# A layer with causal attention and a complex linear layer on eight cores: attention steps of two heads by two key tiles

## The chip, the cores and the metric

One Trainium2 chip, eight cores. Each core runs the same program on four of the 32 sequences; nothing passes between cores. The metric is device time in microseconds of the slowest core, the median of the runs.

## What is computed

The reference, cut to what matters (B = 32, T = 2048, D = 1024, H = 16 heads):

```python
xn = _layernorm(x, axis=-1)
# attention: q and k of a head are six numbers, an exterior product of two 4-vectors
L_q = exterior((xn @ W1_q.T).reshape(B, T, H, 4), (xn @ W2_q.T).reshape(B, T, H, 4))
L_k = exterior((xn @ W1_k.T).reshape(B, T, H, 4), (xn @ W2_k.T).reshape(B, T, H, 4))
scores = einsum('bqhc,bkhc->bhqk', L_q, L_k @ _J6.T) * 6 ** -0.5
attn = softmax(where(causal, scores, -inf), axis=-1)
v = (xn @ W_v.T + b_v).reshape(B, T, H, 64)
a = einsum('bhqk,bkhd->bqhd', attn, v).reshape(B, T, D) @ W_out.T + b_out
# the other branch: weights unfolded from small factors G1, G2; xr, xi are the halves of xn
f = concat([xr @ Wr.T - xi @ Wi.T + bias_real, xr @ Wi.T + xi @ Wr.T + bias_imag])
return x + a + f
```

`exterior` takes the six products p1[i] p2[j] - p1[j] p2[i] and divides by their norm.

## The kernel before

A core has 64 tiles of 128 tokens, in 16 chunks of four tiles (512 tokens); a sequence is four chunks, and w = 0 to 3 is a chunk's place in it. While the attention of chunk c runs, TensorE also gets "units": for chunk c + 1 two q,k units (`qk_unit`, 8 passes) and eight V units (`v_unit`, 8 passes), for chunk c - 1 eight output units (`out_unit`, 16 passes, both branches). A pass is four matmuls of 32 columns each in four column tiles of the array, 512 columns moving (`by_columns`). All units write the one PSUM bank F and are evicted by the DVE (VectorE); the next unit waits for that.

Attention goes by four groups g of four heads and by key tiles kt, 4w + 4 of them; one (g, kt) is a step. `scores` puts the four heads' scores (6 features each, one row tile of the array per head) into the four banks of S, and ScalarE takes exp into one of three buffers ex. At w = 2 and 3, on all but the last two key tiles, a step's scores and exponentials go by two pairs of heads, so that S is refilled by halves; else all four banks go at once. `mask` (DVE) zeroes the part above the diagonal in the last four key tiles. `sums`, two steps later, accumulates over kt: OA and OB (two halves of the 64 V columns) and DN (the denominators, with a stationary of ones), each a bank, with the group's four heads in the four column tiles. At a group's end `reciprocals` (ScalarE, Ln and Exp) and `normalize` (DVE, two multiplies into oT) empty the three banks; the next group's first `sums` waits for that.

The order of everything is written out by the program's own loop: per step scores, sums of the step before last, and then as many passes of units as `quotas` gives it by rough costs of ScalarE and TensorE; one piece of background work (layernorm of chunk c + 2, the exterior products) follows each eviction on the DVE. Each engine works off its queue in that order. SP issues the loads of x, the DMA transposes and the stores; POOL (GpSimd) adds outb to the residual tiles xb and at the start unfolds the weights wr, wi (`ffn_weights`).

Ahead of the first chunk stand: all loads, the layernorm and transposes (on TensorE) of tiles 0 to 3, two q,k units each followed by its exterior products and transposes, eight V units, tiles 4 to 7. Behind the last chunk stand its eight output units.

## Time and profile before

| | us |
|---|---|
| median of 3 runs (1905.21 to 1913.3) | 1909.33 |
| span of the profiled execution, slowest of 8 cores (core 5) | 1912.6 |
| spans of the other seven cores | 1883.5 to 1907.1 |
| busy: TensorE matmuls, ScalarE, VectorE, GpSimd | 1613.9, 1200.9, 693.3, 246.5 |
| first exponential of chunk 0 begins | 117.3 |
| last exponential of chunk 15 ends | 1868.9 |

The profiled execution is one run with the hardware profiler; its span stands 3.3 us above the median. Busy time of TensorE is a union of matmuls whose ends are modelled, so 100% of it is not TensorE's peak. An idle engine costs nothing unless it is the one that others wait for, which is why the rows further down are cut by chunk: each kind of chunk has another limit.

### The profile page before, as it was taken

The page shows a single profiled execution, that of the slowest core. Times are in us where ns is not written, and L with a number is a line of the kernel's source. Part 1 is how long each engine was busy: PE and PEld are TensorE (multiplying, and loading weights), DVE is VectorE, ACT ScalarE, POOL GpSimd, SP SyncE. Part 2 cuts the span into 40 slices and gives each one's busy share as a digit, 9 for nine tenths or more (in the row PEclk, how much of TensorE's full clock was granted, in tenths as well). Part 3 has the DMA queues.
Part 4 walks back from the last instruction along what each step waited for, and adds up shares of the span by engine and source line. Part 5 has one row for each costly group of instructions (what it writes and reads, how often), then busy time and mean ns, then how long its engine had stood idle before and what let it go on. Part 6 is the DMA issues. An engine that isn't in the chain of part 4 may idle for free.

```text
span 1912.6 us, 57310 instructions; the slowest of 8 cores (1883.5 to 1912.6 us)
## 1 busy us (share of the span) xinstructions
PE 1613.9 (84%) x24704; PEld 632.8 (33%) x24704; DVE 693.3 (36%) x1323; ACT 1200.9 (63%) x1361; POOL 246.5 (13%) x199
## 2 busy tenths in 40 slices
PE   1456788899988888999988888999988889989997
PEld 0222333333334433333334433333334333332223
DVE  2555533322335543332335543332235543221011
ACT  1133567778863567778863566768873556768770
POOL 4830111010011111010011110110010111100001
PEclk9888999999999999999999999999999999998769
DMA  9023142122134442222224432232124431210002
GB/s 185 16 68 100 52 117 62 51 79 51 55 75 129 101 106 62 63 78 51 51 79 109 108 102 63 64 93 51 51 79 100 113 75 46 61 46 23 23 23 89
DMA packets 158487, 141.19 MB, mean 74 GB/s; under 512 B 128160, under 2 KB 132384, under 8 KB 158240
## 3 DMA queue, kind: packets, MB, share of 16 engines
q1 hardware_dynamic: 153856, 132.75, 26.4%
q0 software_dynamic: 4384, 4.78, 1.7%
q8 instruction: 199, 3.26, 0.7%
q14 instruction: 48, 0.39, 0.1%
HBM read 78.32 MB, written 33.55 MB: 58 GB/s over the span
## 4 chain that ended last, share of the span: by engine, by line
PE 65%; ACT 14%; DVE 10%; issue 7%; SPq 2%; DMA 1%; DVEq 0%; ACTq 0%
PE F L280 35%; PE S L536 13%; ACT ex L544 11%; PE OA L572 7%; PE DN L572 5%; PE OB L572 5%; DVE oT L593 3%; DVE xb L453 1%; DVE vt L413 1%; ACT rden L585 1%; ACT rden L583 1%; DMA xst<-x 1%; DVE qks L299 1%; SPq L185 1%; DVE xnb L223 1%
## 5 line engine op out<-in xcount | busy, mean ns | idle before, releaser
L544 ACT ACTIVATE ex<-S 128x1024 bf16<-128x1024 f32 (+3 forms) x1024 | 1075.5, 1077 | 513.5 <-PE S L536 502.3
L536 PE MATMUL S<-fq,fk 6*128 6x512 bf16 (+3 forms) x2560 | 385.7, 362 | 61.4 <-ACT ex L544 49.7
L426 POOL TENSOR_TENSOR xb<-xb,outb 128x512 f32<-128x512 f32 x128 | 166.8, 1324 | 1621.9 <-DMA xb<-x 1545.7
L280 PE MATMUL F<-wv,xnT 128*32 128x512 bf16 x4096 | 270.9, 400 | 40.6 <-DVE qks L300 16.4
L572 PE MATMUL OA<-ex,vt 128*32 128x512 bf16 (+3 forms) x2560 | 242.9, 369 | 71.3 <-DVE oT L593 65.7
L280 PE MATMUL F<-wo,oT 128*32 128x512 bf16 x4096 | 280.1, 385 | 3.0 <-DVE oT L593 3.0
L536 PEld LDWEIGHTS S<-fq,fk 6*128 6x128 bf16 x2560 | 102.0, 91 | 471.0 <-issue 466.9
L572 PE MATMUL OB<-ex,vt 128*32 128x512 bf16 (+3 forms) x2560 | 239.3, 362 | 0.0
L572 PE MATMUL DN<-ex,ones 128*32 128x512 bf16 (+3 forms) x2560 | 238.6, 361 | 0.0
L453 DVE TENSOR_TENSOR xb<-F,xb 128x512 f32<-128x512 f32 x128 | 88.4, 690 | 378.7 <-PE F L280 229.5
L554 DVE TENSOR_TENSOR ex<-ex,tri 128x512 bf16<-128x512 bf16 x256 | 108.2, 433 | 307.8 <-ACT ex L544 307.2
L413 DVE CAST vt<-F 128x512 bf16<-128x512 f32 x128 | 88.4, 691 | 235.8 <-PE F L280 170.3
L280 PEld LDWEIGHTS F<-wv,xnT 128*32 128x32 bf16 x4096 | 110.3, 100 | 163.8 <-issue 91.4
L280 PE MATMUL F<-wr,xnT 128*32 128x512 bf16 x2048 | 142.7, 389 | 18.1 <-DVE vt L413 10.5
L280 PEld LDWEIGHTS F<-wo,oT 128*32 128x32 bf16 x4096 | 103.2, 97 | 114.1 <-issue 39.6
L572 PEld LDWEIGHTS OA<-ex,vt 128*32 128x32 bf16 x2560 | 68.3, 93 | 197.7 <-issue 181.4
L593 DVE TENSOR_TENSOR oT<-OA,rden 128x512 bf16<-128x512 f32 x64 | 44.1, 690 | 130.1 <-ACT rden L585 130.0
L572 PEld LDWEIGHTS DN<-ex,ones 128*32 128x32 bf16 x2560 | 71.5, 100 | 57.5 <-issue 9.5
L280 PE MATMUL F<-wi,xnT 128*32 128x512 bf16 x1024 | 72.2, 395 | 12.6 <-DVE vt L413 7.5
L280 PE MATMUL F<-wqk,xnT 128*32 128x256 bf16 x2048 | 70.6, 285 | 7.1 <-DVE vt L413 3.5
L280 PEld LDWEIGHTS F<-wr,xnT 128*32 128x32 bf16 x2048 | 50.7, 97 | 77.5 <-issue 45.8
L280 PE MATMUL F<-wn,xnT 128*32 128x512 bf16 x1024 | 73.9, 385 | 0.0
(61 smaller groups left out, 847.8 us busy)
## 6 DMA issues: line engine op xcount, KB each, us to landing
xst<-x SPq DMA_DIRECT2D x64, 512.0 KB, 4.4
xb<-x SPq DMA_DIRECT2D x64, 512.0 KB, 3.6
y<-xb SPq DMA_DIRECT2D x64, 512.0 KB, 2.9
wv<-wvT POOLq DMA_DIRECT2D x4, 512.0 KB, 22.1
wo<-woP POOLq DMA_DIRECT2D x4, 512.0 KB, 32.9
fq<-fpad SPq DMA_TRANSPOSE x60, 2.5
fk<-fpad SPq DMA_TRANSPOSE x60, 2.5
xnT<-xnb SPq DMA_TRANSPOSE x56, 3.5
```

Source lines behind the costliest of these rows:

```text
L185: d_g2.inc(SY.dma_start(fview(G1O + (ri * 4 + j) * 128, [[1, 128]]), dview(g1_d[ri], j * 8 * 128, [[128, 8], [0, 16], [1, 128]])), 16)
L223: x_used[s] = vS.inc(VE.tensor_scalar(xnb[u][:], xst[s][:], q[:, 12:13], q[:, 15:16], OP.subtract, OP.mult))
L280: ins = TE.matmul(F[32 * j:32 * j + 32, lo:hi], stationary[:, 32 * j:32 * j + 32], moving, start=start, stop=stop, tile_position=(0, 32 * j))
L299: vS.inc(VE.tensor_copy(view(qks, 0, [[96, 8], [1, 64]]), view(F, 0, [[64, 8], [1, 64]])))
L413: v_in[t, half] = vS.inc(VE.tensor_copy(vt[:, o:o + 512], F[:]))
L426: gS.inc(GE.tensor_tensor(xb[s][:, h * 512:(h + 1) * 512], xb[s][:, h * 512:(h + 1) * 512], outb[:, h * 512:(h + 1) * 512], OP.add))
L453: n = vS.inc(VE.tensor_tensor(xb[s][:, cols], F[:], xb[s][:, cols], OP.add))
L536: ins = TE.matmul(S[:, m * 512 + off:(m + 1) * 512], fk[32 * m:32 * m + 6, o:o + 128], fq[c % 2][32 * m:32 * m + 6, g * 512 + off:(g + 1) ...
L544: n = sS.inc(SE.activation(view(ex[i % 3], m0 * 512 + off, dims), view(S, m0 * 512 + off, dims), AF.Exp, scale=SCALE))
L554: return (vS, vS.inc(VE.tensor_tensor(blk, blk, view(tri, 0, [[0, 4], [1, 128]]), OP.mult)))
L572: ins = TE.matmul(acc[32 * m:32 * m + 32, off:512], ones[:, 0:32] if part == 2 else vt[:, o:o + 32], e[:, m * 512 + off:(m + 1) * 512], st ...
L593: vS.inc(VE.tensor_tensor(oT[c % 2][:, o:o + 512], acc[:], rden[:], OP.mult))
```

## The change

Attention now goes by head pairs hp (eight a chunk) and pairs j of key tiles (2w + 2): a step is two heads by two key tiles, still four matmuls of scores, one in each row tile (`r` = 2 x head + tile). For that the features are laid out anew: a key block of 32 rows holds its head's six features in eight of them and zeros in the rest, and the query block (four heads in 32 rows) is copied into all four row tiles. `scale` issues six multiplies and a copy for three multiplies, and three DMA transposes for four.

S has five banks. Three banks take r = 0 to 2 and are read by one exponential; r = 3 goes to bank 0 or, at w > 0 in turn, to bank 4, and is read by a second one. The next step's scores wait for the exponential of the three banks and for the one of their own alternate bank, two steps back. At w = 0 only bank 0 alternates, and bank 4 is a second bank for units (`take_bank`).

OA and OB become one bank O (two heads, two halves, in four column tiles); DN holds each head's sums by even and odd key tile apart. At a pair's end `raw_sums` (DVE) adds the two parts of DN into SBUF and copies O out, four instructions on 64 partitions; `reciprocals` and `normalize` run once for two pairs, `normalize` on POOL as one instruction, except in the first and the last chunk. The first sums of a pair come behind the step's units (`pull`). At the end, and before chunk 0, units rotate over four banks.

First loads: tiles 0 to 3 of x go first, the V weights wait for tile 3, tiles 4 to 7 (into other buffers) for half of these, and wo and seven of the eight weight blocks of POOL come behind the first exterior products. The buffers xst are two for three.

The core of the diff:

```diff
         S = ps("S", 2560)
-        OA = ps("OA", 512)
-        OB = ps("OB", 512)
+        O = ps("O", 512)
+        bank_at = [(F, 0), (S, 2048), (O, 0), (DN, 0)]
+        def take_bank():
+            k = ring[0][turn[0] % len(ring[0])]
+            turn[0] += 1
+            vS.wait(TE, bank_free[k])
+            if k == 1:
+                sS.wait(TE, alt_free[1])
+            return k
...
+        for t in range(4):
+            load_x(t)
...
+        d_x[3].wait(GE, 16)
...
+        d_wv[0].wait(SY, 32)
+        for t in range(4, 8):
+            load_x(t)
...
+            sS.wait(TE, max(s3_free[0], alt_free[alt]))
+            if alt:
+                vS.wait(TE, bank_free[1])
...
+            for r in range(4):
+                off = off1 if r == 3 else off0
+                col = 2048 * alt if r == 3 else 512 * (r + 1)
...
+                ins = TE.matmul(S[:, col + off:col + 512], fk[32 * r:32 * r + 32, o:o + 128],
+                                fq[c % 2][32 * r:32 * r + 32, q + off:q + 512],
+                                start=True, stop=True, tile_position=(32 * r, 0))
...
+            s3_free[0] = sS.inc(SE.activation(view(ex[i % 3], off0, [[512, 3], [1, 512 - off0]]),
+                                              view(S, 512 + off0, [[512, 3], [1, 512 - off0]]),
+                                              AF.Exp, scale=SCALE))
+            alt_free[alt] = sS.inc(SE.activation(ex[i % 3][:, 1536 + off1:2048],
+                                                 S[:, 2048 * alt + off1:2048 * alt + 512],
+                                                 AF.Exp, scale=SCALE))
...
+            if first:
+                vS.wait(TE, bank_free[3])
+            for m, r in enumerate((0, 2, 1, 3) if hp % 2 == 0 else (1, 3, 0, 2)):
+                lo = off[r % 2]
+                ins = TE.matmul(DN[32 * m:32 * m + 32, lo:512], ones[:, 0:32], e[:, r * 512 + lo:(r + 1) * 512],
+                                start=first, stop=last, tile_position=(0, 32 * m))
...
+            if first:
+                vS.wait(TE, bank_free[2])
+            for par in range(2):
+                lo = off[par]
...
+                    ins = TE.matmul(O[32 * m:32 * m + 32, lo:512], vt[:, o:o + 32],
+                                    e[:, r * 512 + lo:(r + 1) * 512],
+                                    start=(first and par == 0), stop=(last and par == 1),
+                                    tile_position=(0, 32 * m))
...
+        def raw_sums(c, hp, dn, om):
+            base, other = 64 * (hp % 2), 64 - 64 * (hp % 2)
+            half = slice(base, base + 64)
+            wait_for(VE, group_free[0])
+            tS.wait(VE, dn)
...
+            vS.inc(VE.tensor_copy(den[half, lo:512], DN[other:other + 64, lo:512]))
+            vS.wait(VE, vS.n)
+            bank_free[3] = vS.inc(VE.tensor_tensor(den[half, :], DN[half, :], den[half, :], OP.add))
+            tS.wait(VE, om)
+            for part in range(2):
+                bank_free[2] = vS.inc(VE.tensor_copy(oraw[half, part * 512:part * 512 + 512],
+                                                     O[64 * part:64 * part + 64, :]))
...
+            eng, own = (VE, vS) if c == 0 or c == NC - 1 else (GE, gS)
+            sS.wait(eng, r)
...
+            ins = eng.tensor_tensor(view(oT[c % 2], g * 1024, [[512, 2], [1, 512]]),
+                                    view(oraw, 0, [[512, 2], [1, 512]]), view(den, 0, [[0, 2], [1, 512]]), OP.mult)
...
+                scores(i, c, hp, j)
+                p = pend.popleft() if len(pend) == 2 else None
+                target += quota[k]
+                step_ends()
+                if p is not None and p[3] > 0:
+                    sums(*p)
+                    if p[3] == 2 * (p[1] % NCH) + 1:
+                        step_ends()
...
+                pull(units, state, min(target, 15.0) if w == 0 and k == 0 else target)
+                if p is not None and p[3] == 0:
+                    sums(*p)
```

`step_ends` moves the oldest open end on by one stage (`raw_sums`, then for every second pair `reciprocals`, `normalize`), so these stages lie a step apart.

What the change moves, at three places. First TensorE in an unmasked step of w = 2 or 3; L536 and L577 are scores, L572, L611 and L622 sums, L280 and L316 units. Before:

```order
L536 MATMUL S<-fq,fk 128x512 [waits sem_s]
L536 MATMUL S<-fq,fk 128x512
L572 MATMUL OA<-ex,vt 32x512 x4
L572 MATMUL OB<-ex,vt 32x512 x4
L572 MATMUL DN<-ex,ones 32x512 x4
L536 MATMUL S<-fq,fk 128x512 [waits sem_s]
L536 MATMUL S<-fq,fk 128x512
L280 MATMUL F<-wo,oT 32x512 x12
```

And now:

```order
L577 MATMUL S<-fq,fk 128x512 [waits sem_s]
L577 MATMUL S<-fq,fk 128x512 x3
L611 MATMUL DN<-ex,ones 32x512 x4
L622 MATMUL O<-ex,vt 32x512 x8
L316 MATMUL F<-wv,xnT 32x512 x8
```

The second slot of scores between sums and units is gone; the number of matmuls of a step is the same.

Second the DVE at w = 0, in the first steps of chunk 4, between an eviction of V (vt) and one of an output unit (xb). Before, a group's end is the two L593:

```order
L593 TENSOR_TENSOR oT<-OA,rden 128x512 [waits sem_s]
L593 TENSOR_TENSOR oT<-OB,rden 128x512
L413 CAST vt<-F 128x512 [waits sem_t]
L339 TENSOR_REDUCE n<-ub 128x64 [waits sem_v]
L342 TENSOR_SCALAR n<-n 128x64 [waits sem_v]
L554 TENSOR_TENSOR ex<-ex,tri 128x4x128
L453 TENSOR_TENSOR xb<-F,xb 128x512 [waits sem_t,sem_g]
```

Now a pair's end, L642 to L647, stands there, and its first row waits for POOL's multiply of the group before (sem_g):

```order
L454 CAST vt<-F 128x512 [waits sem_t]
L376 TENSOR_REDUCE n<-ub 128x64 [waits sem_v]
L379 TENSOR_SCALAR n<-n 128x64 [waits sem_v]
L595 TENSOR_TENSOR ex<-ex,tri 128x2x2x128 [waits sem_s] x2
L642 COPY den<-DN 64x512 [waits sem_g,sem_t]
L644 TENSOR_TENSOR den<-DN,den 64x512 [waits sem_v]
L647 COPY oraw<-O 64x512 [waits sem_t]
L647 COPY oraw<-O 64x512
L495 TENSOR_TENSOR xb<-F,xb 128x512 [waits sem_t]
```

Four instructions per pair have taken the place of two per group of two pairs, and the eviction of the next unit stands behind them.

Third TensorE at the start, from the first q,k unit (wqk) over the transposes of the features (fpad) to the first V unit. Before:

```order
L280 MATMUL F<-wqk,xnT 32x256 [waits sem_wqk]
L280 MATMUL F<-wqk,xnT 32x256 x63
L239 MATMUL S<-tri,fpad 128x128 [waits sem_v,sem_s]
L239 MATMUL S<-tri,fpad 128x128 x7
L239 MATMUL S<-tri,fpad 128x128 [waits sem_s]
L239 MATMUL S<-tri,fpad 128x128 x7
L280 MATMUL F<-wqk,xnT 32x256 x64
```

And now:

```order
L316 MATMUL F<-wqk,xnT 32x256 [waits sem_wqk]
L316 MATMUL F<-wqk,xnT 32x256 x63
L316 MATMUL S<-wqk,xnT 32x256 [waits sem_s]
L316 MATMUL S<-wqk,xnT 32x256 x31
L316 MATMUL S<-wqk,xnT 32x256 [waits sem_s]
L316 MATMUL S<-wqk,xnT 32x256 x31
L273 MATMUL S<-tri,fpad 128x128 [waits sem_v]
L273 MATMUL S<-tri,fpad 128x128 x15
```

The second unit's matmuls stand ahead of the first one's transposes, in another bank.

## Rows read from the trace of the kernel before

**Rows 1.** Windows by chunk: stretch, length; busy PE, PEld, DVE, ACT, POOL; clock, DMA.
```profile
117.30:185.40 68.10, 47.30 (x656) 20.34 (x652) 36.38 (x78) 26.01 (x34) 0.00 (x0) 0.81 0.30 78
...
553.90:625.80 71.90, 60.02 (x1160) 30.43 (x1156) 41.86 (x83) 27.20 (x37) 10.49 (x8) 1.00 0.41 110
625.80:716.80 91.00, 76.93 (x1412) 34.70 (x1407) 41.36 (x83) 56.80 (x52) 10.35 (x8) 1.00 0.40 102
...
1153.70:1278.40 124.70, 113.89 (x1672) 41.41 (x1668) 41.62 (x83) 91.19 (x109) 10.47 (x8) 0.96 0.27 69
1278.40:1423.40 145.00, 134.49 (x1930) 45.99 (x1926) 40.70 (x83) 121.62 (x141) 10.62 (x8) 1.00 0.24 60
...
1712.60:1868.90 156.30, 147.03 (x1526) 40.77 (x1522) 16.91 (x32) 118.17 (x128) 9.99 (x8) 0.76 0.08 28
1868.90:1912.60 43.70, 30.95 (x549) 15.31 (x540) 7.84 (x12) 1.23 (x2) 7.53 (x6) 0.99 0.27 97
```

**Rows 2.** Waits of TensorE in a chunk of w = 2: total, times, longest, us.
```profile
PE OA L572 <- DVE oT L593: 4.6, 4, 1.7
```

**Rows 3.** Timeline at w = 3: start, length (us), engine, line, operation, count; idle before.
```profile
1300.11 0.39 PE L536 MATMUL S<-fq,fk 6*128 6x512 bf16 x2
...
1300.43 0.40 PE L572 MATMUL OA<-ex,vt 128*32 128x512 bf16 x4
...
1301.19 0.39 PE L536 MATMUL S<-fq,fk 6*128 6x512 bf16 x2
...
1301.51 0.62 PE L280 MATMUL F<-wo,oT 128*32 128x512 bf16 x8
...
1302.06 0.39 PE L536 MATMUL S<-fq,fk 6*128 6x512 bf16 x2
```

**Rows 4.** Timeline at w = 1, a step without pairs.
```profile
651.33 1.88 ACT L544 ACTIVATE ex<-S 128x2048 bf16<-128x2048 f32 x1 [0.65 <-PE S L536]
...
660.51 0.39 PE L536 MATMUL S<-fq,fk 6*128 6x512 bf16 x4
...
660.84 0.40 PE L572 MATMUL OA<-ex,vt 128*32 128x512 bf16 x4
```

**Rows 5.** Groups by shape, exponentials: busy us, mean ns, idle before and its releasers.
```profile
L544 ACT ACTIVATE ex<-S 128x1024 bf16<-128x1024 f32 x768 | 760.0, 1023 | 245.4 <-PE S L536 234.4
...
L544 ACT ACTIVATE ex<-S 128x2048 bf16<-128x2048 f32 x96 | 180.2, 1877 | 127.7 <-PE S L536 127.5 <-issue 0.2
...
L544 ACT ACTIVATE ex<-S 128x1536 bf16<-128x1536 f32 x32 | 46.4, 1450 | 47.5 <-PE S L536 47.5
...
L544 ACT ACTIVATE ex<-S 128x512 bf16<-128x512 f32 x64 | 38.2, 597 | 85.2 <-PE S L536 85.2
```

**Rows 6.** Groups by shape, DVE and POOL.
```profile
L426 POOL TENSOR_TENSOR xb<-xb,outb 128x512 f32<-128x512 f32 x128 | 166.8, 1324 | 1621.9 <-DMA xb<-x 1545.7 <-DVE qks L299 76.1
...
L593 DVE TENSOR_TENSOR oT<-OA,rden 128x512 bf16<-128x512 f32 x64 | 44.1, 690 | 130.1 <-ACT rden L585 130.0
...
L325 DVE TENSOR_TENSOR ub<-qks 128x192 f32<-128x192 f32 x32 | 16.7, 520 | 0.0
```

**Rows 7.** Timeline of the start, before the first exponential.
```profile
10.49 1.01 PE L239 MATMUL S<-tri,xnb 128*128 128x128 bf16 x8 [10.49 <-DVE xnb L223]
...
14.51 1.01 PE L239 MATMUL S<-tri,xnb 128*128 128x128 bf16 x8 [3.01 <-DVE xnb L223]
...
33.37 1.04 POOL L478 TENSOR_TENSOR vt<-vt 128x512 f32<-128x512 f32 x1 [13.45 <-DMA vt<-g2x]
...
37.98 0.69 DVE L206 BATCH_NORM_STATS2 stat<-xst 128x6 f32<-128x512 f32 x1 [23.62 <-DMA xst<-x]
...
45.61 3.60 PE L280 MATMUL F<-wqk,xnT 128*32 128x256 bf16 x64
...
50.74 1.43 DVE L325 TENSOR_TENSOR ub<-qks 128x192 f32<-128x192 f32 x1
...
78.40 3.35 PE L280 MATMUL F<-wv,xnT 128*32 128x512 bf16 x32
```

More of the change, by code:

```diff
@@ L412, in v_unit @@
             o = (t % RING) * 1024 + half * 512
-            v_in[t, half] = vS.inc(VE.tensor_copy(vt[:, o:o + 512], F[:]))
-            evicted(v_in[t, half])
+            v_in[t, half] = vS.inc(VE.tensor_copy(vt[:, o:o + 512], bank(k)))
+            evicted(k, v_in[t, half])
         def load_xb(t):
@@ L599, in build, with ends_of @@
+        def ends_of(c):
+            while ends and ends[0][1] <= c:
+                step_ends()
         ext = deque()
@@ L663, in build @@
             lns.popleft()()
+        while later:
+            later.popleft()()
+        s3_free[0] = alt_free[0] = max(pe_free)
         def chunk_units(c):
@@ L677, in chunk_units @@
             else:
-                units.extend([qk[0], vs.popleft(), vs.popleft()])
+                units.append(qk[0])
+                units.extend(vs.popleft() for _ in range(4 if c % NCH == 0 else 2))
                 while outs:
@@ L764, in build @@
         while pend:
-            finish_sums(pend.popleft())
-        while ends:
-            normalize(*ends.popleft())
-        for t in range(CH):
-            for half in range(2):
-                for _ in out_unit((NC - 1) * CH + t, half):
-                    pass
+            sums(*pend.popleft())
+        ends_of(NC)
+        ring[0] = [0, 1, 2, 3]
+        outs = deque(out_unit((NC - 1) * CH + t, half) for t in range(CH) for half in range(2))
+        begun = deque()
+        while outs or begun:
+            while outs and len(begun) < 4:
+                begun.append(outs.popleft())
+                for _ in range(8):
+                    next(begun[-1])
+            for _ in begun.popleft():
+                pass
             while later:
```

406 lines of the change are left out of this document (207 added, 199 removed).

## The prediction

> **What bounds the kernel now.** I first cut the profiled execution (span 1912.6 us) at the first exponential of each chunk and read each engine's busy time per stretch [rows 1]. The reader should see four kinds of chunk, by w, the chunk's place in its sequence. At w = 2 and 3 TensorE is busy 113.9 of 124.7 and 134.5 of 145.0 us, ScalarE only 91.2 and 121.6: TensorE is the bound, and ScalarE is not far behind. At w = 1 TensorE has 76.9 of 91.0, at w = 0 60.0 of 71.9, and the rest is waiting. The last chunk has fewer TensorE units, yet takes 156.3 us, at a mean granted clock of 0.76 of 2.4 GHz. Ahead of the first chunk lie 117.3 us, behind the last 43.7, of which TensorE works 30.9.
>
> Next I read one wait [rows 2]: in a chunk of w = 2 the four starts of a new group stand 4.6 us behind the DVE's normalizing. Then the inside of a step [rows 3]: with scores by pairs a step has two score slots, 1300.11 to 1300.43 and 1301.19 to 1301.51, 0.32 each, a slot of three sums (0.76), and one of two unit passes (0.55). From 0.76 = 3p + s and 0.55 = 2p + s a pass of four column tiles costs p = 0.21 and a change between scores and the rest s = 0.13. In chunks without pairs four heads' scores take one slot of 0.33 (660.51 to 660.84), but ScalarE then stands 0.65 us from one exponential's end to the next one's start [rows 4]. Durations of single instructions come from the groups by shape [rows 5, 6]; the start of the program from its timeline [rows 7].
>
> **The change, part by part.** The sum is made against 1912.6 us; the median of the runs is 1909.3, so 3.3 come off at the end.
>
> *Scores of four per step at w = 2, 3.* The number of steps and of matmuls stays. Of two slots of 0.32 and the pair's extra change of 0.13 one slot of 0.33 is left: 0.32 + 0.32 + 0.13 - 0.33 = 0.44 us less TensorE per unmasked step, 32 of them at w = 2 and 48 at w = 3. The masked steps lose about 2 us a chunk in the same way. TensorE: 113.9 - 14.1 - 2 = 98 and 134.5 - 21.1 - 2 = 111.
>
> *Exponentials of 1536 and 512.* 1.45 + 0.60 = 2.05 us a step, the same as two of 1.02 and more than the one of 1.88 that w = 0, 1 had [rows 5]. Masked steps grow, since the third bank of the three takes the wider range: per head pair 1536 + 384 and 768 + 128 columns. 384 and 128 are not in the trace; at (1023 - 597)/512 = 0.83 ns a column I estimate 0.49 and 0.28, 768 (between 512 and 1024) 0.81. So 3.03 a pair, 24.2 a chunk. What else ScalarE does in a chunk is read at w = 0: 27.2 busy less four groups' masked steps at 1.88 + 1.45 + 1.02 + 0.60 leaves 7.4. So it needs at w = 2 32 x 2.05 + 24.2 + 7.4 = 97.2 and at w = 3 48 x 2.05 + 31.6 = 130.0. TensorE may refill three banks once the 1536 part is read, while ScalarE works 0.60 on the 512 part: of the gap of 0.65 [rows 4] 0.05 is left, 3 us in 64 steps, if TensorE stands ready.
>
> So w = 3 becomes bound by ScalarE: 130.0 + 3 + some 5 for the ends of eight head pairs (0.6 each) = 138, from 145.0. At w = 2 both engines need 98; with as many waits as now (10.8) 110, from 124.7. The last chunk, with some 3 us of small work less: 135, from 156.3, if the clock stays up.
>
> *Ends of head pairs.* There were 64 ends of groups with two DVE instructions of 0.69 [rows 6], 1.4 us; there are now 128 with four (DN's half copied, the halves added, O's two halves copied out). No 64-partition instruction is in the trace. By the columns each costs 0.69, by the area 0.35; I take 0.69, the row of the same width: 2.8 an end, bounds 1.4 to 2.8. The first sums of the next pair stand behind one pull of units, about a step later (2.1 us or more), and DN is needed before O; so most of the 2.8 is covered, and I leave 0.6 an end. If that cover is gone, see the second rival. Behind these four in the DVE's queue stand evictions, masks and layernorm pieces, on which TensorE's unit banks wait. The multiply moves to POOL, one instruction of 1024 columns, 2 x 1.32 = 2.6 us by [rows 6], four a chunk; the next even pair's copies wait for it, two or more steps later.
>
> *w = 1.* TensorE 78, ScalarE 16 x 2.05 + 31.6 = 64. Fewer waits on scores and accumulators, more on the busier DVE: 90 for 91.0.
>
> *w = 0.* A second unit bank takes away most of the 12 us of waits. But the DVE goes from 41.9 to 41.9 - 5.5 + 8 x 2.8 + 3 (six scalings and a copy for three, twice) = 62, by the lower bound 51, beside 61 on TensorE. Two engines so close in one chain of waits: 70 for 71.9, bounds 65 to 78.
>
> *First loads.* Now tile 3 comes only at 37.98, behind the weights' loads; with x first, tiles follow each other by 14.51 - 10.49 = 4.0 us [rows 7] and the fourth is transposed and evicted by 25. Both q,k units then run without a wait between them, to 31. From 45.61 to 78.40 two units took 32.8, of which 3.6 each are matmuls: 12.8 of DVE, transposes and evictions for one, now 28 + 2 x 12.8 = 53 for the start of the V units, for 78.4. Four V units (8 us), then layernorm and transposes of four tiles at 4.0, and 2: first exponential at 79, for 117.3, minus 38 (bounds 72 and 90).
>
> *Chunk 0 pays for it.* POOL's eight weight blocks ran from 33.37 to before 117.3, at most 10.5 each; seven now start at about 53 and run into chunk 0, where POOL was idle [rows 1]. A DVE instruction of two SBUF inputs took 1.43 us beside POOL, 0.52 on average [rows 6, 7]; some 20 such fall into that stretch, 18 us. DVE: 36.4 - 5.5 + 22 + 4 x 1.4 + 3 = 62, with 18 80. I take 78 for 68.1 (bounds 66 and 82).
>
> Of such neighbours the Trainium skill ("SBUF — State Buffer", the section on its two separate sides) says that a DVE instruction with two SBUF inputs and a GpSimd one exclude each other for a whole instruction. The row above bears that out in direction. By it a mask at w = 0 could wait 2.6 us behind each multiply on POOL, 4 x 2.6 x 3 = 32 us in all; by the row's excess of 0.9 it is 11, within the bounds above.
>
> *End.* Eight units alternate over four banks, without the waits for the one bank; the loads of xb behind each store now show. Of 12.7 us without TensorE I take 6 away.
>
> The sum: start -38, chunk 0 +10, w = 0 3 x -2, w = 1 4 x -1, w = 2 4 x -15, w = 3 3 x -7, last -21, end -6: -146. Chunks of one kind differ by up to 7 us; what I take off is by kind. 1912.6 - 146 - 3.3 = **1763 us**.
>
> **The rivals.**
> 1. *Waits go further down.* If the 64-partition instructions cost near 0.35 and POOL disturbs little, the DVE is at 51 at w = 0: start 73, chunk 0 68, w = 0 65, w = 1 86, w = 2 106, w = 3 136: 6 + 10 + 15 + 16 + 16 + 6 = 69 less, **1694**. For it: TensorE's share is still only 0.83 and 0.85 at w = 0 and 1.
> 2. *The end of each head pair stops TensorE; slower than before.* DN and O are one bank each. If copies begin late (an eviction and two layernorm instructions of the same width ahead, 3 x 0.69) or each takes over a microsecond, the whole chain of 2.8 + 0.2 stands open instead of 0.6: 128 x 2.4 = 307, **2070**. It decides from 146/128 = 1.1 us more an end. For it: the wait of 4.6 us in four ends [rows 2] is just this, and it was 1.15 an end. Against it: the pull between.
> 3. *ScalarE's gap stays; slower too.* If TensorE is still in units when the 1536 part ends, 0.65 a step stays: w = 3 172, w = 2 128, 4 x 34 + 4 x 18 = 208 more, **1971**. It decides from 146/448 = 0.33 us a step (64 and 48 steps, four times). Against it: TensorE needs 111 of 134 us at w = 3.
> 4. *The clock falls.* The last chunk ran at 0.76 on average, the other chunk of w = 3 at 1.00. TensorE's 147.0 us there are about 112 at full clock, 89 after the change; wholly at 1.2 GHz they are 178, above ScalarE's 128: 178 - 135 = 43 more, **1806**. For it: TensorE will stand idle more of each step than before. Against: the same matmuls come in the same step time. The Trainium skill ("TensorE: Matmul & The Clock Gate", "A second HAM failure mode: psum-queue depth-cycling") says that short idles between groups of matmuls make the clock swing; rows 1 agree for the last chunk and not for w = 3.
>
> **How the numbers follow.** Forecast 0.50, rival 1 0.22, rival 4 0.14, rivals 2 and 3 0.07 each. The forecast's own range, from the bounds of start, chunk 0 and w = 0, is 1729 to 1802. To leave out no more than 0.2, the range goes from rival 1 to beyond rival 4 (the upper bounds of start, chunk 0 and w = 0 stand 39 above the forecast, and the clock may come on top): 1690 to 1835. Rivals 2 and 3 have degrees; past their points of decision I put 0.08, near them 0.02. A measurement of this kernel tells about 0.5% from no change: faster by more 0.90, within 0.02, slower 0.08.
>
> **What would show it.** First exponential near 79 us; score slots of 0.33 and ScalarE without gaps at w = 3, in chunks of 139; at w = 2 110; the DVE near 60 us busy a chunk; waits of sums on the copies under 0.8 an end; the last chunk at a clock near 1. It is wrong if TensorE's waits for O and DN pass 1.1 us an end, if ScalarE stands 0.3 us or more each step, or if w = 0 is above 78.

## The result, and the profile after

The changed kernel takes 2034.1 us (median) against 1907.3 us of the kernel before in the same comparison: 1.066 of before, 95% interval 1.062 to 1.070. Forecast were 1763 us and a gain. The profiled execution has a span of 2031.7 us. Cut at each chunk's first exponential, as [rows 1]; columns: stretch, length, busy PE, PEld, DVE, ACT, POOL with counts, granted clock, DMA share, GB/s.

```profile
80.80:171.70 90.90, 49.64 (x752) 22.60 (x747) 63.95 (x113) 28.81 (x50) 35.55 (x27) 0.74 0.28 59
563.60:641.70 78.10, 64.55 (x1160) 34.81 (x1156) 57.09 (x115) 29.64 (x53) 14.99 (x9) 0.91 0.38 99
1116.20:1256.60 140.40, 92.73 (x1414) 45.95 (x1410) 65.13 (x122) 60.33 (x85) 24.49 (x15) 0.82 0.30 70
1256.60:1375.40 118.80, 97.62 (x1670) 43.35 (x1666) 59.83 (x115) 90.85 (x117) 19.44 (x12) 0.99 0.29 73
1375.40:1516.40 141.00, 116.34 (x1924) 47.95 (x1920) 61.93 (x115) 121.59 (x148) 19.44 (x12) 0.99 0.23 61
1849.50:1987.70 138.20, 99.43 (x1540) 36.97 (x1536) 38.63 (x59) 119.65 (x136) 13.30 (x9) 0.99 0.09 32
1987.70:2031.70 44.00, 32.26 (x536) 15.94 (x526) 10.45 (x15) 1.27 (x3) 7.53 (x6) 0.92 0.27 97
```

The reader should compare line by line with [rows 1]. The start, w = 3 and the last chunk came near the forecast (79, 138, 135). At w = 2 the chunk shown has 118.8 us and the four have 117.0 to 123.3, for 110. The loss is at w = 1: 140.4 us for 91.0, and 127.3 to 140.4 in all four, 533 us for 374 together. That alone is 159 us. There no engine is full, and the clock is 0.82. Chunk 0 lost 23 us, and the three later chunks of w = 0 (78.1, 76.8 and 84.1) lost 20 together.

The waits of the whole span (engine, line, tile, releaser: us, times, longest us):

```profile
PE DN L611 <- DVE ex L595: 188.1, 83, 10.2
PE F L316 <- DVE xb L495: 61.7, 23, 9.7
DVE den L642 <- POOL oT L663: 41.8, 5, 11.6
DVE stat L237 <- DMA xst<-x: 35.3, 14, 5.7
DVE den L641 <- POOL oT L663: 30.3, 3, 10.9
PE O L622 <- DVE oraw L647: 15.6, 27, 0.9
```

L595 is the mask. TensorE's masked sums wait 188 us for masks; in the kernel before, where L554 is the mask, it was 4:

```profile
PE OA L572 <- DVE ex L554: 4.1, 9, 1.0
```

Its waits for the copies of O are 15.6 us for 128 head pairs, 0.12 each.

How such a wait arises, at the start of a chunk w = 1 (timeline: start, length, engine, line, operation, count, idle before and its end; POOL, DVE, PE, ACT apart):

```profile
1118.97 2.48 POOL L467 TENSOR_TENSOR xb<-xb,outb 128x512 f32<-128x512 f32 x2 [11.33 <-DMA xb<-x]
1121.41 2.34 POOL L663 TENSOR_TENSOR oT<-oraw,den 128x1024 bf16<-128x1024 f32 x1
...
1123.97 0.17 DVE L641 MEMSET den<- 64x128 f32 x1 [10.88 <-POOL oT L663]
...
1125.44 1.40 DVE L647 COPY oraw<-O 64x512 f32<-64x512 f32 x2
1126.76 0.41 DVE L595 TENSOR_TENSOR ex<-ex,tri 128x512 bf16<-128x512 bf16 x1
...
1127.31 0.62 PE L611 MATMUL DN<-ex,ones 128*32 128x384 bf16 x4 [9.34 <-DVE ex L595]
...
1111.43 0.63 ACT L655 ACTIVATE den<-den 128x512 f32<-128x512 f32 x1
...
1129.33 1.45 ACT L583 ACTIVATE ex<-S 128x1536 bf16<-128x1536 f32 x1 [11.17 <-PE S L577]
```

The reciprocals (L655) were ready at 1112.1. GpSimd's next instruction, an addition to a residual tile, waited for its load until 1118.97, and the normalisation stood behind it. Behind the normalisation the DVE's first instruction of `raw_sums` waited 10.9 us, behind that the mask, behind that TensorE, behind that ScalarE. TensorE had stood idle from 1118.0, and at 1120.8 its granted clock fell to 1.2 GHz for 17 us; a V unit took 3.60 us there for 1.90.

Single sizes were right (groups by shape: busy, mean ns, idle):

```profile
L583 ACT ACTIVATE ex<-S 128x1536 bf16<-128x1536 f32 x512 | 741.5, 1448 | 487.1 <-PE S L577 487.1
L586 ACT ACTIVATE ex<-S 128x512 bf16<-128x512 f32 x384 | 227.2, 592 | 0.0
L647 DVE COPY oraw<-O 64x512 f32<-64x512 f32 x256 | 175.7, 686 | 6.0
L663 POOL TENSOR_TENSOR oT<-oraw,den 128x1024 bf16<-128x1024 f32 x56 | 132.8, 2371 | 691.5 <-ACT den L655 435.4 <-ACT rn L384 123.3 <-ACT stat L245 115.0
```

### The profile page after: what moved, and what is told of

It reads as the page before. It is cut to its first block, busy times and chain, and to the rows that moved or that the text cites. A ratio compares the mean times of both kernels' runs of the same rounds, so it can differ in the third digit from the quotient of the medians.

```text
span 2031.7 us, 57935 instructions; the slowest of 8 cores (2014.8 to 2031.7 us)
## 1 busy us (share of the span) xinstructions
PE 1515.0 (75%) x24800; PEld 698.8 (34%) x24800; DVE 1016.6 (50%) x1875; ACT 1224.7 (60%) x1613; POOL 377.3 (19%) x255
## 4 chain that ended last, share of the span: by engine, by line
PE 44%; DVE 18%; ACT 15%; issue 10%; DMA 7%; POOL 2%; SPq 1%; DVEq 0%; ACTq 0%; POOLq 0%
PE F L316 22%; ACT ex L583 14%; PE S L577 7%; PE O L622 6%; PE DN L611 5%; DVE oraw L647 4%; DMA xst<-x 3%; DMA xb<-x 3%; DVE ex L595 2%; DMA y<-xb 2%; PE S L316 2%; DVE den L642 1%; POOL oT L663 1%; DVE xnb L254 1%; DVE xb L495 1%
## 5 line engine op out<-in xcount | busy, mean ns | idle before, releaser
L583 ACT ACTIVATE ex<-S 128x1536 bf16<-128x1536 f32 (+1 forms) x640 | 845.0, 1320 | 669.5 <-PE S L577 669.3
L611 PE MATMUL DN<-ex,ones 128*32 128x512 bf16 (+3 forms) x2560 | 247.2, 365 | 190.9 <-DVE ex L595 188.1
L622 PE MATMUL O<-ex,vt 128*32 128x512 bf16 (+3 forms) x5120 | 372.6, 357 | 16.2 <-DVE oraw L647 15.6
L577 PE MATMUL S<-fq,fk 32*128 32x512 bf16 (+3 forms) x2560 | 244.3, 364 | 154.1 <-ACT ex L583 145.7
L586 ACT ACTIVATE ex<-S 128x512 bf16<-128x512 f32 (+2 forms) x640 | 324.2, 507 | 0.0
L316 PE MATMUL F<-wv,xnT 128*32 128x512 bf16 x3392 | 229.3, 406 | 49.9 <-DVE xb L495 31.5
L663 POOL TENSOR_TENSOR oT<-oraw,den 128x1024 bf16<-128x1024 f32 x56 | 132.8, 2371 | 691.5 <-ACT den L655 435.4
L316 PE MATMUL F<-wo,oT 128*32 128x512 bf16 x3520 | 255.2, 395 | 4.8 <-POOL oT L663 4.8
L577 PEld LDWEIGHTS S<-fq,fk 32*128 32x128 bf16 x2560 | 73.9, 91 | 439.2 <-issue 439.2
L642 DVE COPY den<-DN 64x512 f32<-64x512 f32 (+1 forms) x128 | 82.9, 647 | 246.8 <-PE DN L611 197.8
L611 PEld LDWEIGHTS DN<-ex,ones 128*32 128x32 bf16 x2560 | 70.3, 95 | 316.4 <-issue 295.2
L647 DVE COPY oraw<-O 64x512 f32<-64x512 f32 x256 | 175.7, 686 | 6.0
L622 PEld LDWEIGHTS O<-ex,vt 128*32 128x32 bf16 x5120 | 144.2, 98 | 93.1 <-issue 46.2
L595 DVE TENSOR_TENSOR ex<-ex,tri 128x512 bf16<-128x512 bf16 x256 | 113.4, 460 | 117.5 <-ACT ex L586 110.6
L316 PEld LDWEIGHTS F<-wv,xnT 128*32 128x32 bf16 x3392 | 97.6, 102 | 150.7 <-issue 75.9
L316 PE MATMUL F<-wr,xnT 128*32 128x512 bf16 x1760 | 145.1, 429 | 1.0 <-DVE xb L495 1.0
L316 PEld LDWEIGHTS F<-wo,oT 128*32 128x32 bf16 x3520 | 111.2, 101 | 85.8 <-issue 29.5
L644 DVE TENSOR_TENSOR den<-DN,den 64x512 f32<-64x512 f32 x128 | 88.2, 689 | 14.0 <-DVE den L642 0.9
L316 PE MATMUL F<-wn,xnT 128*32 128x512 bf16 x944 | 85.9, 445 | 0.0
```

The lines of the kernel that those rows point to most:

```text
L316: ins = TE.matmul(bank(k, lo, hi, 32 * j, 32 * j + 32), stationary[:, 32 * j:32 * j + 32], moving, start=start, stop=stop, tile_position=( ...
L577: ins = TE.matmul(S[:, col + off:col + 512], fk[32 * r:32 * r + 32, o:o + 128], fq[c % 2][32 * r:32 * r + 32, q + off:q + 512], start=True ...
L583: s3_free[0] = sS.inc(SE.activation(view(ex[i % 3], off0, [[512, 3], [1, 512 - off0]]), view(S, 512 + off0, [[512, 3], [1, 512 - off0]]), ...
L586: alt_free[alt] = sS.inc(SE.activation(ex[i % 3][:, 1536 + off1:2048], S[:, 2048 * alt + off1:2048 * alt + 512], AF.Exp, scale=SCALE))
L595: return (vS, vS.inc(VE.tensor_tensor(blk, blk, view(tri, 0, [[0, 2], [0, 2], [1, 128]]), OP.mult)))
L611: ins = TE.matmul(DN[32 * m:32 * m + 32, lo:512], ones[:, 0:32], e[:, r * 512 + lo:(r + 1) * 512], start=first, stop=last, tile_position=( ...
```

## The experiments

Theory A: GpSimd's queue. Theory B: the DVE's order, masks behind other work. Theory C: the single unit bank at w = 1. A is tried by two edits of the changed kernel (e1, e3), B by one (e4) and C by one (e2). Ratios are to the kernel before; differences in us are differences of ratios times 1910.

**e1_norm_dve**

```diff
-            eng, own = (VE, vS) if c == 0 or c == NC - 1 else (GE, gS)
+            eng, own = VE, vS
```

> The changed kernel with one edit: VectorE writes the normalised heads in all sixteen chunks, not in the first and the last alone, so that GpSimd has only the residual's additions. Three theories of why the changed kernel is 124 us slower than before (its four chunks w=1 alone lost 159 us). A, GpSimd's queue: the normalisation (2.37 us) stands in GpSimd's order behind additions that wait up to 33 us for a load, VectorE's copies of the next head pair wait for it (72 us in 8 waits), and masks, TensorE and its clock follow. B, VectorE's own order: a mask stands behind pair-end copies (2.8 us), evictions and feature pieces, and TensorE waits for it (188 us in 83 waits). C, the single unit bank of w>=1: TensorE waits 62 us in 23 waits for an eviction that stands behind the copies. The edit takes the 72 us of waits away and adds 56 normalisations of 1.53 us = 85 us to VectorE, 24 us of them in the chunks w=1. A expects 40 to 100 us less than the changed kernel (1.01 to 1.045 of before). B expects 10 to 60 us more (1.07 to 1.10). C expects a change under 20 us either way.

1.029 (1.026 to 1.033): 70 us less, although the DVE got more work. That is what A expected, and it speaks against B. But TensorE still waited 152.7 us for masks.

**e2_two_banks**

```diff
-            alt = alt_turn[0] if w else 0
+            alt = alt_turn[0] if w > 1 else 0
...
-            ring[0] = [0, 1] if w == 0 else [0]
+            ring[0] = [0, 1] if w <= 1 else [0]
```

> The changed kernel with one edit: the chunks w=1 use two unit banks, as w=0 does, and so have no second score slot for the fourth score tile. C (single unit bank) expects the waits of the units for an eviction in the chunks w=1 (13 to 17.5 us a chunk, about 60 in all) to go and 40 to 80 us less than the changed kernel (1.02 to 1.045 of before). A and B expect under 20 us less, since the masks still come late. Against all three: without the slot each step with 2.04 us of exponentials could stand 0.44 us more on ScalarE, at most 128 x 0.44 = 56 us, but ScalarE stands idle 66 to 81 us in each such chunk.

1.042 (1.036 to 1.048): 46 us less; TensorE's waits for an eviction into F fell from 61.7 to 4.2 us. C holds for its part.

**e3_xb_late**

```diff
             d_xb[s].inc(SY.dma_start(xb[s][:], x_d[t * 128:(t + 1) * 128, :]), 16)
+
+        def add_xb(t):
+            s = t % 2
+            while d_xb[s].n < 16 * (t // 2 + 1):
+                later.popleft()()
             d_xb[s].wait(GE, d_xb[s].n)
...
+            if half == 0 and c < NC - 1:
+                add_xb(t)
             k = take_bank()
```

(in the last chunk's output units `add_xb` comes behind the first eight passes).

> The changed kernel with one edit: GpSimd's two additions of the bias to a residual tile are put in its queue when the output unit that needs the tile is begun, not right behind the issue of its load, so that a normalisation no longer stands behind an addition that waits for a DMA. Nothing moves to VectorE. A (GpSimd's queue) expects VectorE's 72 us of waits for the normalisation to fall under 20, and 60 to 120 us less than the changed kernel (1.00 to 1.035 of before), the clock of the chunks w=1 back above 0.95 from 0.82 to 0.87. B (VectorE's order) expects 10 to 40 us less, with TensorE's waits for masks above 110 of 188 us. C (single unit bank) expects under 20 us less.

1.040 (1.037 to 1.042): 51 us less. The DVE's waits for the normalisation left the list, as A expected. But the gain lies between B's 40 and A's 60, the clock at w = 1 rose only to 0.86 to 0.89 and not above 0.95, and the waits for masks stayed at 172.9 us, as B expected.

**e4_mask_first**

```diff
                 scores(i, c, hp, j)
                 p = pend.popleft() if len(pend) == 2 else None
+                if pend and pend[-1][3] >= 2 * (pend[-1][1] % NCH):
+                    m = pend.pop()
+                    pend.append(m[:4] + (mask(*m),))
                 target += quota[k]
                 step_ends()
...
-                if pend and pend[-1][3] >= 2 * (pend[-1][1] % NCH):
-                    p = pend.pop()
-                    pend.append(p[:4] + (mask(*p),))
                 pend.append((i, c, hp, j, (sS, sS.n)))
```

> The changed kernel with one edit: the mask of a step is put in VectorE's order right behind the next step's scores, ahead of the pair-end copies, evictions and feature pieces of that step instead of behind them. B (VectorE's order) expects TensorE's waits for masks to fall from 188 us under 60 and 80 to 150 us less than the changed kernel (0.985 to 1.025 of before). A (GpSimd's queue) expects 20 to 50 us less: the copies still wait 72 us for GpSimd, but no mask stands behind them, only evictions. C expects under 20 us less, and the wait for an eviction at w=1 stays at 60 us or grows, as evictions now stand behind masks too.

The change had moved the masks: in the kernel before, a step's mask stands right behind the scores and sums of the next step, in the changed kernel behind the copies, evictions and pieces of that step too. The section on the change does not say so; the edit puts the mask ahead of these again.

1.011 (1.008 to 1.013): 106 us less, by an order alone. B was the largest part. The waits for masks are down to 35.8 us, those for evictions are as before:

```profile
PE F L316 <- DVE xb L495: 62.6, 27, 8.0
PE DN L611 <- DVE den L644: 36.2, 9, 10.7
PE DN L611 <- DVE ex L595: 35.8, 25, 4.7
```

w = 0 fell to 67 and w = 2 to 114; w = 1 still took 121 to 127 (500 us in all four, for 533), with the wait behind GpSimd of above at its start (12.4 us). So two thirds of what the masks' order cost lay outside w = 1.

**Together: e5_mask_and_xb, e6_three_edits, e8_copies_late.** The edits are those above: e5 has those of e4 and e3, e6 that of e2 as well. e8 is e5 with the pair-end copies put behind the units:

```diff
                     sums(*p)
-                    if p[3] == 2 * (p[1] % NCH) + 1:
-                        step_ends()
...
                 pend.append((i, c, hp, j, (sS, sS.n)))
+                if p is not None and p[3] == 2 * (p[1] % NCH) + 1:
+                    step_ends()
```

> The edits of e4_mask_first (masks ahead of a step's copies) and e3_xb_late (residual additions put in GpSimd's queue when their output unit begins) together. Alone they gave 1.011 and 1.040 of before. In e4_mask_first only the chunks w=1 still stand at 120.6 to 126.7 us where before took 91 to 98; in one of them VectorE stood 12.4 us for a normalisation that stood behind a residual addition waiting for its load, TensorE 10.8 us and the clock fell to half for 17 us. If that queue is what is left (A as B's complement), the chunks w=1 fall to 95 to 110 us and the time to 1840 to 1880 us (0.963 to 0.985 of before). If the single unit bank (C) or the clock itself is what is left, they stay above 115 us and the time above 1900 us (0.995).

> e5_mask_and_xb with the edit of e2_two_banks as well (two unit banks and no score slot in the chunks w=1). TensorE waited 15.9 us for an eviction in a chunk w=1 of e4_mask_first, each time about 2 us behind a head pair's copies. C expects 10 to 16 us less a chunk, 40 to 64 us in all, against e5_mask_and_xb. If the units' waits only fill time that the steps leave, or if the lost score slot costs as much, the two are within 10 us.

> e5_mask_and_xb with the copies of a head pair's sums put in VectorE's order behind the units' evictions of that step, not ahead of them; the single unit bank stays at w>=1. If the units' waits come from evictions behind copies, TensorE's waits for an eviction (62.6 us in 27 waits in e4_mask_first) fall under 20 us, and the time is 30 to 60 us under that of e5_mask_and_xb, near e6_three_edits. If what the copies free (the banks of the sums and of the denominators) is then late, TensorE waits for those copies instead (36 us in 9 waits in e4_mask_first) and the time is as e5_mask_and_xb or up to 40 us above it.

e5: 0.980 (0.973 to 0.987), w = 1 at 112, a little above the expected band. e6: 0.961 (0.957 to 0.966), 35 us less than e5, w = 1 at 101 to 106; somewhat less than C's 40. e8: 0.976 (0.971 to 0.981), 8 us less than e5, where 30 to 60 less, or anything from as much to 40 more, was expected. The waits for evictions (xb) fell from 47.6 us in e5 to 17.3, and the waits for what the copies free rose to 48.9 (O, from 22.4) and 29.2 (DN, from under 1), so most of the wait changed its place. The second bank was the remedy, not the order of the copies.

**e7_start_only and e9_start_three_x.** e7 is the kernel before with the new first loads and, as in the change, two places (buffers `xst`) for x tiles behind the eighth. e9 is e7 with a third place:

```diff
-        xst = [sb(f"xst{i}", D, F32) for i in range(2)]
+        xst = [sb(f"xst{i}", D, F32) for i in range(3)]
...
-            return t if t < 8 else 4 + t % 2
+            return t if t < 8 else (8, 4, 5)[(t - 8) % 3]
```

> The kernel before with the change's first part alone: the reordered first loads, their eight places, the output weights' load and GpSimd's weight blocks moved behind the first units; attention as before, one unit bank. In the changed kernel the first exponential began at 80.8 us for 117.3, and chunk 0 took 91.0 us for 68.1. If the start is a gain by itself, the first exponential begins at 80 to 90 us, chunk 0 keeps within 75, and the time is 1870 to 1885 us (0.98 to 0.987 of before). If it is given back in chunk 0 (VectorE beside GpSimd's weight blocks, masks that wait), chunk 0 takes 85 to 95 us and the time is 1890 to 1910 us (0.99 to 1.0).

> e7_start_only (the kernel before with the new first loads) with a third place for the x tiles behind the eighth, as before had. In e7_start_only the first exponential began 27 us earlier than before, chunk 0 took 14 us more, and the chunks behind it 2 to 6 us more each, with layernorm statistics waiting 42 us in 13 waits for a load from chunk 1 on. If the two places of the change cost that, the chunks from 1 on come back to before's 72 to 75, 91 to 94, 125 and 145 to 147 us, and the time falls from 1.019 to 0.98 to 0.99 of before (1875 to 1895 us). If the loss has another cause (the order of the loads on SyncE's queue behind waits), it stays above 1.01.

e7 missed both bands: 1.019 (1.011 to 1.027), slower than before. The first exponential came at 90 us, chunk 0 took 83, and each later chunk a few more. Waits of the statistics for loads in e7, then in e9:

```profile
DVE stat L220 <- DMA xst<-x: 55.0, 15, 7.4
```

```profile
DVE stat L220 <- DMA xst<-x: 5.3, 1, 5.3
```

Before had 34.3 us of these, 23.6 of them in one wait at the start [rows 7]. e9 is at 0.984 (0.978 to 0.991), in the expected band: the third place is worth 66 us in this kernel (each of the two ratios is known to some 14 us), and the new start by itself is a gain of 1.6%.

**e10_three_x and e16_bf16_alone.** e10 is e6 with the third place; to make room the copies of O are bf16 (`oraw`, F32 to BF16). e16 is e6 with the bf16 copies alone. In e6 the missing place was seen so (timeline, DVE and PE, line numbers nine higher than in the changed kernel):

```profile
667.44 0.69 DVE L237 BATCH_NORM_STATS2 stat<-xst 128x6 f32<-128x512 f32 x1 [5.86 <-DMA xst<-x]
...
668.95 0.74 DVE L604 TENSOR_TENSOR ex<-ex,tri 128x512 bf16<-128x512 bf16 x2
...
669.50 0.62 PE L620 MATMUL DN<-ex,ones 128*32 128x384 bf16 x4 [6.10 <-DVE ex L604]
```

> e6_three_edits with a third place for x tiles; the copies of O are kept in bf16 to make room for it. In e6_three_edits a statistics instruction stood 5.9 us for a load, with two masks behind it, and TensorE 6.1 us for those masks. If such waits are on the path, the chunks w=1 fall from 101 to 106 us to 92 to 98 and chunk 0 from 87.5 to under 82: 25 to 45 us less than e6_three_edits (0.937 to 0.95 of before). If they are covered, the two are within 8 us.

> e6_three_edits with the copies of O in bf16 and two places for x tiles as in the changed kernel: what e10_three_x has beside the third place. If the third place made e10's 53 us, this is within 10 us of e6_three_edits (0.956 to 0.966 of before). If the narrower copies made it (a shorter copy, a shorter normalisation), it is 20 us or more below (under 0.951).

e16: 0.959 (0.955 to 0.963), as e6. e10: **0.9335 (0.928 to 0.939), 1786.9 us**, 53 us less than e6 where 45 was the most expected, and faster than both kernels. Its windows, the same chunks as above:

```profile
83.80:162.60 78.80, 50.49 (x752) 23.46 (x748) 64.98 (x112) 28.74 (x50) 31.96 (x24) 0.77 0.31 68
506.80:574.80 68.00, 61.88 (x1161) 32.66 (x1156) 59.12 (x118) 29.76 (x53) 17.24 (x10) 0.95 0.40 107
987.80:1082.30 94.50, 79.10 (x1414) 40.51 (x1410) 72.74 (x123) 60.41 (x85) 19.92 (x12) 0.98 0.39 98
1082.30:1194.60 112.30, 97.68 (x1670) 43.05 (x1666) 59.61 (x115) 90.85 (x117) 18.92 (x12) 0.98 0.33 83
1194.60:1333.70 139.10, 115.23 (x1926) 47.22 (x1922) 60.64 (x115) 121.61 (x149) 21.41 (x14) 1.00 0.23 62
1607.10:1740.90 133.80, 99.60 (x1540) 36.43 (x1536) 37.73 (x59) 119.65 (x136) 13.95 (x9) 0.99 0.09 33
```

w = 1 took 94.5 us here with the DVE busy 72.7, more than the 65.1 with which it took 140.4, in as many instructions (123 and 122; the last section says why they took longer). So the DVE's busy time did not make the loss; what stood behind what, and the places, did.

**e13_x_alone, e14_all_but_mask, e15_before_mask_late.** e13 is the changed kernel with the third place (and bf16) alone. e14 is e10 without the edit of the masks. e15 is the kernel before with its masks moved to the end of a step:

```diff
-                if pend and pend[-1][3] >= 4 * (pend[-1][1] % NCH):
-                    p = pend.pop()
-                    pend.append(p[:4] + (mask(*p),))
-                pend.append((i, c, g, kt, (sS, sS.n)))
...
                 pull(units, state, target)
+                if pend and pend[-1][3] >= 4 * (pend[-1][1] % NCH):
+                    p = pend.pop()
+                    pend.append(p[:4] + (mask(*p),))
+                pend.append((i, c, g, kt, (sS, sS.n)))
```

> The changed kernel with one edit: a third place for x tiles (and the copies of O in bf16, to make room). Together with the three other edits it gave 53 us (1840 to 1787); taking two places for three cost the kernel before 71 us (1887 to 1958). If the causes add up, it gives 40 to 80 us alone: 1.025 to 1.045 of before. If the masks behind copies and GpSimd's queue cover it, under 20 us: above 1.055.

> e10_three_x with the masks back in the place that the change gave them, behind a step's copies, evictions and pieces: the other three edits without this one. With e3_xb_late's edit in place the masks' order was worth 108 us (1986 to 1878), alone 105 us (2034 to 1929). If the order costs by itself, 1860 to 1900 us (0.97 to 0.99 of before). If it only cost because the queue that it put the masks into was stopped by loads and by GpSimd, the masks now come in time there too: 1790 to 1820 us (under 0.955).

> The kernel before with one edit: its masks at the end of a step, behind the units' evictions and the normalisation, as in the changed kernel; all else as before. If the order of the masks costs by itself, 40 to 100 us more (1.02 to 1.05 of before), with TensorE's waits for masks on the list. If it costs only beside the copies of the head pairs' sums (128 x 2.8 us against 64 x 1.4 us here), under 15 us more (below 1.008).

e13: 1.043 (1.037 to 1.048), 45 us less. e14: 0.994 (0.990 to 0.998), just above the expected band: the masks' order costs 116 us also where loads and GpSimd's queue stop nothing. TensorE's waits for masks, in e10 and then in e14:

```profile
PE DN L620 <- DVE ex L604: 40.1, 39, 3.3
```

```profile
PE DN L620 <- DVE ex L604: 157.2, 89, 4.2
```

e15: 1.1125 (1.107 to 1.118), 215 us more, twice what was expected at most. In e15 there are no copies of pair ends and no normalisation on GpSimd, so the order costs by itself. (The edit also takes the count of exponentials that a step's sums wait for later, as the changed kernel does; TensorE's sums waited 1.2 us for ScalarE in e15 and 1.3 before, so that is not it.) Its wait for masks, then the mechanism at w = 1 (DVE, PE):

```profile
PE OA L572 <- DVE ex L554: 154.0, 78, 7.2
```

```profile
754.64 0.69 DVE L453 TENSOR_TENSOR xb<-F,xb 128x512 f32<-128x512 f32 x1 [4.00 <-PE DN L572]
755.43 0.56 DVE L331 TENSOR_TENSOR ua<-ua,ub 128x384 f32<-128x384 f32 x1
756.10 0.56 DVE L333 TENSOR_TENSOR ub<-ua 128x384 f32<-128x384 f32 x1
756.57 0.75 DVE L554 TENSOR_TENSOR ex<-ex,tri 128x512 bf16<-128x512 bf16 x2
...
752.22 1.25 PE L280 MATMUL F<-wo,oT 128*32 128x512 bf16 x20
...
757.14 0.51 PE L572 MATMUL OA<-ex,vt 128*32 128x384 bf16 x4 [1.94 <-DVE ex L554]
```

The two masks stood behind an eviction whose unit was at TensorE until past 752.22; the eviction waited even for the sums behind that unit, since this kernel takes the count it waits for when the unit's generator is resumed, a step later. The DVE idled 4.0 us, evicted, did two pieces, then the masks, and TensorE waited for those. Each engine waits for the other in turn, while in the old order the masks were done beside the unit. In the changed kernel an eviction waits for its own unit's last matmul only (`mm`); that may be why the order costs half as much there, but it was not tried.

**e11_no_blocks and e12_one_copy** price two terms of the prediction, on e6.

```diff
-                    ffn_weights(ri, j)
+                    gS.inc(GE.memset((wr, wi)[ri][:, j * 512:(j + 1) * 512], 0.0))
...
+        gS.wait(GE, gS.n)
```

```diff
-            for part in range(2):
+            for part in range(1):
```

(in e12 `normalize` reads the one copied half twice)

> e6_three_edits with the seven later weight blocks of GpSimd left out (their places are filled with zeros, so the feed-forward part of the output is not computed). The prediction put 18 us of VectorE's slower instructions beside these blocks into chunk 0. If that is right, chunk 0 falls from 87.5 us to 68 to 75 and the time by 12 to 20 us (0.951 to 0.955 of before). If chunk 0 is long for another reason (the wait of 11.7 us for x tiles, the clock of 0.73), it stays above 82 us and the time within 6 us.

> e6_three_edits with one of the two copies of O at each head pair's end left out (the normalised heads then hold one half twice): 128 x 0.69 = 88 us of VectorE's work less, 0.69 of 2.8 us at each end. The prediction left 0.6 of 2.8 us open; by that 128 x 0.15 = 19 us less at most. If VectorE's own time sets the pace of the chunks w=0 and w=1 once the order is mended (64 of the ends), 35 to 55 us less, those chunks 4 to 7 us shorter each and w=2, 3 as they are. If it sets nothing, under 8 us.

e11: 0.956 (0.951 to 0.960), 11 us less; chunk 0 went from 87.5 to 79.3 us and the DVE's busy time in it from 62.3 to 52.8. That lies between the two expectations: in e6 the blocks cost 8 us of chunk 0, and the third place takes away as much (78.8 in e10, blocks and all). e12: 0.938 (0.931 to 0.945), 44 us less for 88 us of copies, as expected if the DVE's own time sets the pace; w = 1 fell by 3 to 8 us a chunk, w = 0 by 2, w = 2 and 3 by nothing clear. The copies do cost, 0.34 of 0.69 us each on average, most of it at w = 1. The prediction left 0.6 of an end's 2.8 open, which is 0.15 of each copy.

## Why the prediction was wrong, step by step

What the parts of the kernel took against the kernel before, in us, in the profiled executions:

| part | forecast | changed kernel | e10_three_x |
|---|---|---|---|
| up to the first exponential | -38 | -36.5 | -33.5 |
| chunk 0 | +10 | +22.8 | +10.6 |
| w = 0, the other three chunks | -6 | +19.6 | -16.3 |
| w = 1, four chunks | -4 | +159.4 | +0.9 |
| w = 2, four chunks | -60 | -13.8 | -46.7 |
| w = 3, first three chunks | -21 | -14.5 | -20.7 |
| last chunk | -21 | -18.1 | -22.5 |
| end | -6 | +0.2 | +0.3 |
| sum | -146 | +119 | -128 |

**Bound, and scores of four at w = 2 and 3: right in the mechanism; the time of w = 3 came out by two misses that cancel.** The sum for TensorE gave 98 and 111; measured were 97.6 and 116.3. For w = 3 the forecast was 138, measured 141.0. ScalarE is the busiest engine there, as forecast, but with 121.6 us and not the 130.0 worked out, and it stands 19.4 us where 8 were allowed for. An unmasked step in the changed kernel (timeline, ACT and PE):

```profile
1399.10 1.45 ACT L583 ACTIVATE ex<-S 128x1536 bf16<-128x1536 f32 x1 [0.20 <-PE S L577]
...
1400.45 0.59 ACT L586 ACTIVATE ex<-S 128x512 bf16<-128x512 f32 x1
...
1400.70 0.40 PE L577 MATMUL S<-fq,fk 32*128 32x512 bf16 x4 [0.30 <-ACT ex L583]
...
1401.20 1.45 ACT L583 ACTIVATE ex<-S 128x1536 bf16<-128x1536 f32 x1 [0.16 <-PE S L577]
```

The gap is 0.16 to 0.20 here, as in most steps at w = 3, and not 0.05; in the others it is longer, and 19.4 us in 64 steps are 0.30 a step, the mark that was named as showing the forecast wrong. Rival 3's 0.65 in every step did not come. The 130.0 added the lengths of overlapping records: 1.45 and 0.59 begin 1.35 apart. w = 2 took 117.0 to 123.3 for 110; with the masks first it took 112 to 114 (e4), so the masks' order below is most of that miss too. The last chunk was 138.2 for 135, at a clock of 0.99: that part of rival 4 did not come.

**Start: right in the mechanism.** 80.8 for 79. Inside it two misses cancel: the V units began at 47.3 for 53, and from there to the first exponential it was 33.5 us for 26. But "the buffers xst are two for three" stood in the change and had no price in the sum. e9 against e7 puts it at 66 us in the kernel before, e13 at 45 us here. This is a term left out of the sum.

**Chunk 0: 90.9 for 78.** With the third place alone it took 81.1 (e13), with all four edits 78.8 (e10). The 18 us for slower DVE instructions beside GpSimd were too many: e11 shows 9.5 us of the DVE's time and 8 us of the chunk's.

**w = 0: 76.8 to 84.1 for 70**, 79.7 on average, above the mark of 78 that was named as showing it wrong. With the masks first it took 67 to 68 (e4).

**w = 1: the step that failed.** "90 for 91.0" had no sum behind it: "Fewer waits on scores and accumulators, more on the busier DVE". A sum of busy times would not have saved it: the DVE's rose from 41.4 to 65.1 us, and e10 takes 94.5 us with 72.7. The amount has a price (e12), but it is not what made the loss. What failed was to price the DVE by its amount and not by its order. The text did say that evictions, masks and pieces stand behind the copies, and drew no cost from it.

Three things stood unpriced. First, the masks' move behind `pull` and `step_ends` was in the change: 106 us (e4), 116 (e14), 215 in the kernel before (e15). This term belongs to every kind of chunk: of e4's gain 40 us fell at w = 0, 34 at w = 1, 28 at w = 2 and 5 at w = 3. Second, "the next even pair's copies wait for it, two or more steps later" took GpSimd's queue to be free; an addition waiting for its load stood in it: 51 us (e3), 46 of them at w = 1. Third, the units at w = 1 have one bank behind longer copies: 46 us (e2), 41 at w = 1.

These three and the x places give, each alone, 106 + 51 + 46 + 45 = 248 us, together (e10) 253. One after the other (e4, e5, e6, e10) they gave 106, 59, 35 and 53. So the four causes add to within some 11 us each, and they account for the distance from 1.066 to 0.934. At w = 1 they give 34 + 46 + 41 + 19 = 140 of the 159 us that it lost, each alone, and all of it together.

**Ends of head pairs.** 0.69 us by columns was right (0.686). The 0.6 us left open at an end was too little, as e12 shows: one of the four instructions alone cost 0.34. Rival 2, whose time of 2070 is near the result, was not what happened: its waits for O and DN were to pass 1.1 us an end, and were 0.14 (15.6 + 2.5 us in 128). A total near a rival's total is no evidence for that rival.

**Clock.** It fell at w = 1 (0.82 to 0.87 over a chunk), above at 1120.8 during TensorE's wait of 9.3 us, and not in the last chunk, where rival 4 looked for it. TensorE's matmuls at w = 1, as many as before (1414 in a chunk), kept it busy 360 us in the four chunks, for 313 before and 320 in e10 at a clock of 0.96 to 0.98. So part of the loss at w = 1 lies in matmuls at the lower clock behind such waits; no run separates that part from the waits themselves. The Trainium skill ("TensorE: Matmul & The Clock Gate", "A second HAM failure mode: psum-queue depth-cycling") says that short idles between groups of matmuls can make the clock swing. The trace does not show that at w = 3: the clock stayed at 0.99, with an idle of 0.3 us in the step above. What share of its fall at w = 1 is due to short idles stays open.

**End.** 44.0 us for 43.7: the 6 us taken away did not come, and no run shows why.

With its four side effects mended, the change gives 127 us; 146 were forecast. Most of the gain that was worked out was there (the last column of the table), and was more than eaten by orders and places that had no term in the sum. What is still short of the forecast lies at w = 2 (13 us), at the end (6), at w = 1 and at the start (5 each), and w = 0 gave 10 more than forecast.

## What to carry to other kernels

Before summing busy times, write down for each engine what stands ahead, in its queue, of each instruction that another engine waits for. An instruction that is short and urgent (a mask) must not stand behind one that waits for the engine which needs it. The same holds for an engine that seems idle: GpSimd was busy 377 of 2032 us, and still held the chain up, because a waiting instruction blocks as a busy one does. Every line of a change that takes a buffer away or moves a call needs its own term, even if it is zero, with the name of what hides it.
